# A transformer block on one core: another order of the work on all five engines around its first two trips, and another place for the turned row maximum

**Profiler page.** One profiled execution on the slowest core, in us unless ns is written; L12 is line 12 of the kernel. 1 busy time (PEld: TensorE's weight loads), 2 busy tenths in 40 slices (PEclk: granted clock), 3 DMA queues, 4 the chain that ended last, 5 costly groups with the idle time before them and its releaser, 6 DMA issues.

```text
span 459.3 us, 8915 instructions
## 1 busy us (share of the span) xinstructions
PE 392.8 (86%) x3254; PEld 304.6 (66%) x3254; DVE 329.6 (72%) x649; ACT 187.5 (41%) x311; POOL 200.6 (44%) x261
## 2 busy tenths in 40 slices
PE   2476777788998999999999999899999799977774
PEld 1365565556876788668876887588758577755563
DVE  7897577755988588877887798769884956495243
ACT  3861231063328332743166324823382318316322
POOL 5248135145407741575238442845263415324313
PEclk9999789799999999999999999999999999999989
DMA  6800190049005510381009100930064005400000
GB/s 203 277 0 1 47 117 24 2 61 102 1 0 72 71 47 0 49 93 46 0 18 121 46 0 2 114 48 0 4 86 76 2 1 70 73 23 4 1 23 24
DMA packets 23075, 22.39 MB, mean 49 GB/s; under 512 B 2947, under 2 KB 22531, under 8 KB 23043
## 3 DMA queue, kind: packets, MB, share of 16 engines
q1 hardware_dynamic: 23046, 21.99, 29.1%
HBM read 7.08 MB, written 2.10 MB: 20 GB/s over the span
## 4 chain that ended last, share of the span: by engine, by line
PE 46%; DVE 27%; issue 9%; POOL 8%; ACT 6%; DMA 1%; SPq 0%; POOLq 0%; DVEq 0%; ACTq 0%
PE ffn_ps L1144 13%; PE ffn_side L1158 7%; DVE h L739 4%; DVE stats L728 3%; PE att_ps L1168 3%; DVE nmax L832 3%; PE att_ps L1175 3%; PE att_side L1273 3%; PE att_side L1115 3%; ACT pexp L560 3%; POOL rstd L378 2%; PE ffn_side L1107 2%; DVE up L777 2%; PE att_side L1242 2%; DVE nmax L835 2%
## 5 line engine op out<-in xcount | busy, mean ns | idle before, releaser
L394 POOL TENSOR_TENSOR hid_lo<-hid,hid_hi 128x512 f16<-128x512 f32 x64 | 74.5, 1169 | 68.7 <-ACT hid_hi L533 68.4
L777 DVE SCALAR_TENSOR_TENSOR up<-th,ffn_ps 128x512 f32<-128x512 f32 x64 | 43.7, 683 | 42.2 <-ACT th L528 25.1
L528 ACT ACTIVATE th<-ffn_ps,k_tanh 128x512 f32<-128x512 f32 x64 | 44.3, 693 | 70.5 <-PE ffn_ps L1144 70.4
L421 POOL TENSOR_SCALAR_AFFINE_SELECT pexp<-pexp 128x512 f32<-128x512 f32 x64 | 53.4, 861 | 30.3 <-ACT pexp L560 30.3
L1158 PE MATMUL ffn_side<-wd_q,hid_hi 128*128 128x256 f16 x256 | 60.0, 280 | 7.1 <-POOL hid_lo L394 6.9
L375 POOL TENSOR_SCALAR vs<-mv 128x2 f32<-128x2 f32 x32 | 6.5, 202 | 131.6 <-DVE mv L733 131.2
L1158 PE MATMUL ffn_side<-wd_q,hid_lo 128*128 128x256 f16 x256 | 59.8, 279 | 0.0
L533 ACT CAST hid_hi<-hid 128x512 f16<-128x512 f32 x64 | 40.0, 624 | 37.3 <-DVE hid L782 31.5
L560 ACT ACTIVATE pexp<-att_ps 128x1024 f32<-128x1024 f32 x64 | 48.9, 827 | 5.0 <-PE att_ps L1224 4.8
L782 DVE SCALAR_TENSOR_TENSOR hid<-up,ffn_ps 128x512 f32<-128x512 f32 x64 | 43.7, 683 | 6.1 <-PE ffn_ps L1144 3.3
L832 DVE TENSOR_REDUCE nmax<-att_ps 128x4 f32<-128x1024 f32 x32 | 38.8, 1214 | 2.3 <-PE att_ps L1192 2.1
(11 more groups left out here) (172 smaller groups left out, 870.0 us busy)
## 6 DMA issues: line engine op xcount, KB each, us to landing
w_f<-parts SPq DMA_DIRECT2D x48, 128.0 KB, 4.7
q_even<-parts SPq DMA_DIRECT2D x24, 128.0 KB, 4.3
k_even<-parts SPq DMA_DIRECT2D x24, 128.0 KB, 5.4
xin<-in_x SPq DMA_DIRECT2D x8, 256.0 KB, 2.7
out<-x SPq DMA_DIRECT2D x8, 256.0 KB, 2.2
w_f<-in_w_up SPq DMA_DIRECT2D x1, 1024.0 KB, 8.8
w_f<-in_w_gate SPq DMA_DIRECT2D x1, 1024.0 KB, 10.9
w_f<-in_w_down SPq DMA_DIRECT2D x1, 1024.0 KB, 13.4
```

The source lines that it names most:

```text
L394: g.tensor_tensor(hid_lo[:, 2 * u:2 * u + 2], hid[:, u % 2], hid_hi[:, 2 * u:2 * u + 2], ALU.subtract).then_inc(s_hlo[f], 1)
L421: g.affine_select(out=blocks, in_=blocks, compare_op=ALU.is_ge, fill=0.0, base=0, pattern=[[0, HG], [1, P]], channel_multiplier=-1).then_i ...
L528: a.activation(th[:, u % 2], ffn_ps[2 * u % 3][:, :], ACT.Tanh, scale=k_tanh[:, 0:1]).then_inc(s_th[f], 1)
L777: v.scalar_tensor_tensor(up1[:, u % 2], th[:, u % 2], 1.0, ffn_ps[k % 3][:, :], ALU.add, ALU.mult).then_inc(s_up1[f], 1)
```

**Timings so far.**

| | before |
|---|---|
| time, median of 3 runs | 458.29 us (458.25 to 459.85) |
| the profiled execution's own time | 461.0 us |
| its span | 459.3 us |
| PE busy | 392.8 us, 86% |
| DVE busy | 329.6 us, 72% |
| POOL busy | 200.6 us, 44% |
| ACT busy | 187.5 us, 41% |
| PE busy, 44 to 96 us (first and second trip) | 39.30 of 52.00 us |
| PE busy, 206 to 256 us (steady trips) | 47.92 of 50.00 us |
| granted PE clock in these two stretches | 0.84 and 1.00 |

**Task.**

```python
x = x + lru(layernorm(x))       # complex linear recurrence of 32 states, plus D * input
x = x + ffn(layernorm(x))       # silu(up) * gate, then down; 256 -> 1024 -> 256
x = x + attention(layernorm(x)) # 16 heads of 16, causal softmax, biases
x = x + ffn(layernorm(x))       # the same weights as above

def ternary_quant(w):
    scale = mean(abs(w)) + 1e-8
    return clip(round(w / scale), -1, 1) * scale
```

**Modification.** No arithmetic is added or taken away. On POOL the two quarters of the down weight that it quantises come ahead of the first norm of the trip, and the skip of sequence 1 is split around a `hidden_low`. On ACT the signs for those quarters are made ahead of the copy of norm 1.

```diff
-def skip(q, apart=False):
+def skip_products(q):
     pool.wait_ge(s_h[0], q + 1)
...
         g.tensor_tensor(xd[:, t], h[0][:, t], d_b[:, :], ALU.mult).then_inc(s_dh, 1)
-    if apart:
-        pool.wait_ge(s_rec, q * 2 + 2)
+def skip_sums(q):
     for t in range(TT):
...
+def skip(q):
+    skip_products(q)
+    skip_sums(q)
 def hidden_low(f, q, u):
...
 def quantise_down(u):
     pool.wait_ge(s_half, 1)
-    pool.wait_ge(s_sgn[2], u + 1)
+    pool.wait_ge(s_sgn[2], u - 1)
     at = slice(2 * u, 2 * u + 2)
...
 pool.wait_ge(s_maps, 16 * len(maps))
-skip(0, apart=True)
+skip_products(0)
+pool.wait_ge(s_rec, 2)
+skip_sums(0)
 norm_rstd(1, 0)
 def first_trip():
+    quantise_down(2)
+    quantise_down(3)
     norm_rstd(0, 1)
-    for u in (2, 3):
-        quantise_down(u)
-        hidden_low(0, 0, u - 2)
+    hidden_low(0, 0, 0)
+    skip_products(1)
+    hidden_low(0, 0, 1)
+    skip_sums(1)
     hidden_low(0, 0, 2)
     hidden_low(0, 0, 3)
-    skip(1)
     norm_rstd(2, 0)
...
     hidden_low(0, 1, 0)
+    skip(2)
 def second_trip():
...
         hidden_low(0, 1, u)
-    skip(2)
     norm_rstd(2, 1)
```

```diff
-def biased(q, m):
+def biased(q, m, src=None):
     act.wait_ge(s_qk, q * 2 + m + 1)
+    src = att_ps[:, m] if src is None else src
     for t in range(KD):
-        ins = a.activation(qk[:, m * KD + t], att_ps[:, m, t * T:(t + 1) * T], ACT.Identity,
+        ins = a.activation(qk[:, m * KD + t], src[:, t * T:(t + 1) * T], ACT.Identity,
                            bias=(bq4, bk_c)[m][:, t:t + 1], scale=(HD ** -0.5, 1.0)[m])
...
 def max_turned(q):
     act.wait_ge(s_mt, q + 1)
-    a.copy(nmax_t[:, :], att_side[0:3 * H, 0:P].bitcast(BF16)).then_inc(s_ms, 1)
+    a.copy(nmax_t[:, :], att_ps[0:3 * H, 2, 0:P].bitcast(BF16)).then_inc(s_ms, 1)
 def exp(q, k):
...
 magnitudes(2)
+sign(2, 2)
+sign(2, 3)
 copy_hT(1, 0)
...
 def first_trip():
     tanh(0, 0, 0)
-    sign(2, 2)
-    sign(2, 3)
     tanh(0, 0, 1)
...
     biased(0, 1)
+    copy_hT(0, 2)
     tanh(0, 1, 0)
...
 def second_trip():
-    copy_hT(0, 2)
     swiglu(0, 1, (2, 3))
...
     copy_hT(2, 1)
+    biased(1, 0, ffn_ps[0][:, :, :].rearrange("p a t -> p (a t)"))
     max_turned(0)
-    biased(1, 0)
+    biased(1, 1, ffn_ps[1][:, :, :].rearrange("p a t -> p (a t)"))
     copy_hT(1, 2)
-    biased(1, 1)
     exp(0, 0)
     exp(0, 1)
-    tanh(0, 2, 0)
     exp(0, 2)
     copy_heads(0, 0)
+    tanh(0, 2, 0)
     exp(0, 3)
```

```diff
 def quantise(m, us):
     for u in us:
-        dve.wait_ge(s_sgn[m], u + 1 if m == 2 else 1)
+        dve.wait_ge(s_sgn[m], u + 3 if m == 2 else 1)
         if m == 2:
...
 quantise(0, (2,))
+threshold(1)
 normalise(1, 0, x1)
+dve.wait_ge(s_tot, 3)
+link(v.tensor_scalar(wscale[:, 2:3], att_ps[:, 2, 0:1], 1.0 / (D * FE), Q_EPS, ALU.mult, ALU.add))
+v.tensor_scalar(whalf[:, 2:3], wscale[:, 2:3], 0.5, None, ALU.mult).then_inc(s_half, 1)
 quantise(0, (3,))
-threshold(1)
 quantise(1, (0,))
...
 quantise(1, (1, 2, 3))
-dve.wait_ge(s_tot, 3)
-link(v.tensor_scalar(wscale[:, 2:3], att_ps[:, 2, 0:1], 1.0 / (D * FE), Q_EPS, ALU.mult, ALU.add))
-v.tensor_scalar(whalf[:, 2:3], wscale[:, 2:3], 0.5, None, ALU.mult).then_inc(s_half, 1)
 dve.wait_ge(s_half, 1)
 def first_trip():
...
     normalise(1, 1, x1)
+    dve.wait_ge(s_x, 48)
+    moments(0, 2, xin)
     first_parts(0)
+    normalise(0, 2, xin)
     low(1, 1)
...
     take_v(0)
-    dve.wait_ge(s_x, 48)
-    moments(0, 2, xin)
-    normalise(0, 2, xin)
+    recurrence(2)
     hidden(0, 1, (1, 2, 3))
 def second_trip():
-    hidden(0, 1, (4, 5, 6, 7))
-    recurrence(2)
+    hidden(0, 1, (4, 5))
     row_max(0, 0)
+    hidden(0, 1, (6, 7))
     row_max(0, 1)
-    row_max(0, 2)
     dve.wait_ge(s_xbo, 1)
...
     moments(2, 1, x2)
+    row_max(0, 2)
+    normalise(2, 1, x2)
+    residual1(2)
     row_max(0, 3)
-    normalise(2, 1, x2)
     max_parts(0)
-    residual1(2)
     moments(1, 2, x1)
-    dve.wait_ge(s_x, 64)
-    moments(0, 3, xin)
     normalise(1, 2, x1)
-    low(1, 2)
     part0(1)
...
     part2(1)
+    low(1, 2)
+    dve.wait_ge(s_x, 64)
+    moments(0, 3, xin)
     hidden(0, 2, (0,))
```

```diff
-def project(q, m):
+def project(q, m, out=None):
     pe.wait_ge(s_hi[2], q + 1)
+    out = att_ps[:, m] if out is None else out
     for t in range(KD):
         for c in range(KD):
-            ins = t_.matmul(att_ps[:, m, t * T:(t + 1) * T], (wq_s, wk_s)[m][:, c, t * P:(t + 1) * P],
+            ins = t_.matmul(out[:, t * T:(t + 1) * T], (wq_s, wk_s)[m][:, c, t * P:(t + 1) * P],
                             hT[2][:, c], start=(c == 0), stop=(c == KD - 1))
...
     for t in range(TT):
-        ins = t_.transpose(att_side[0:3 * H, t * P // 2:(t + 1) * P // 2].bitcast(BF16),
+        ins = t_.transpose(att_ps[0:3 * H, 2, t * P // 2:(t + 1) * P // 2].bitcast(BF16),
                            nmax_p[:, t].rearrange("p a h -> p (a h)"), ident_b[:, :])
...
 total(1)
+total(2)
 transpose_norm(1, 0)
-total(2)
 def first_trip():
...
     project_v(0)
-    up_gate(0, 1, (0, 1, 2, 3))
+    transpose_norm(0, 2)
+    up_gate(0, 1, (0, 1, 2))
+    input_maps(2)
+    up_gate(0, 1, (3,))
 def second_trip():
-    transpose_norm(0, 2)
-    up_gate(0, 1, (4, 5, 6, 7))
-    input_maps(2)
+    up_gate(0, 1, (4, 5))
     scores(0, 0, 0)
+    up_gate(0, 1, (6, 7))
+    scores(0, 1, 0)
     down(0, 1, 0)
-    scores(0, 1, 0)
+    down(0, 1, 1)
+    output_map(2)
     scores(0, 2, 0)
-    down(0, 1, 1)
+    transpose_norm(2, 1)
     scores(0, 3, 0)
-    output_map(2)
-    transpose_norm(2, 1)
-    pe.wait_ge(s_x1, 3)
+    project(1, 0, ffn_ps[0][:, :, :].rearrange("p a t -> p (a t)"))
     turn_max(0)
-    pe.wait_ge(s_max, N2 - 1)
-    project(1, 0)
+    project(1, 1, ffn_ps[1][:, :, :].rearrange("p a t -> p (a t)"))
     transpose_norm(1, 2)
-    project(1, 1)
-    up_gate(0, 2, (0,))
-    pe.wait_ge(s_qkb, 4)
     logits_t(0, 0, 0)
...
     weigh_v(0, 1)
+    pe.wait_ge(s_x1, 3)
+    pe.wait_ge(s_qkb, 4)
+    up_gate(0, 2, (0,))
+    logits_t(0, 3, 0)
     up_gate(0, 2, (1,))
-    logits_t(0, 3, 0)
     weigh_v(0, 2)
...
     project(b + 1, 0)
-    if rec:
-        pe.wait_ge(s_x1, b + 3)
     turn_max(b)
...
     up_gate(1, b - 1, (3, 4))
-    if rec:
-        pe.wait_ge(s_hi[2], b + 2)
-        transpose_norm(1, b + 2)
     pe.wait_ge(s_qkb, b * 2 + 4)
...
     up_gate(1, b - 1, (5,))
+    if rec:
+        pe.wait_ge(s_hi[2], b + 2)
+        transpose_norm(1, b + 2)
+        pe.wait_ge(s_x1, b + 3)
+    up_gate(1, b - 1, (6,))
     logits_t(b, 1, odd)
-    up_gate(1, b - 1, (6,))
     weigh_v(b, 0)
...
     up_gate(1, b - 1, (7,))
```

More of the change, by code:

```diff
@@ L1379, in trip @@
                 up_gate(1, b - 1, (3, 4))
+                pe.wait_ge(s_qkb, b * 2 + 4)
+                logits_t(b, 0, odd)
+                up_gate(1, b - 1, (5,))
                 if rec:
@@ L1382, in trip @@
                     transpose_norm(1, b + 2)
-                pe.wait_ge(s_qkb, b * 2 + 4)
-                logits_t(b, 0, odd)
-                up_gate(1, b - 1, (5,))
+                    pe.wait_ge(s_x1, b + 3)
+                up_gate(1, b - 1, (6,))
                 logits_t(b, 1, odd)
-                up_gate(1, b - 1, (6,))
                 weigh_v(b, 0)
```

**Predicted.** PE was taken to bound the steady trips, chains between engines the preparation and second trip. The sum was 458.3 - 0.8 - 6.5 + 5.0 = 456.0 us, 8 times in 10 between 449.5 and 461.5.

**Outcome.**

| | before | after |
|---|---|---|
| time, median | 458.83 us (458.25 to 459.85, 4 runs) | 466.43 us (464.09 to 468.04, 4 runs) |
| span of the profiled execution | 459.3 us | 466.3 us |
| DVE adds the attention to sequence 0 (third residual), start | 114.35 us | 112.23 us |
| from there to the next sequence's, five trips with all parts | 48.30, 48.35, 48.36, 48.37, 47.59 us | 50.03, 49.83, 49.84, 49.84, 48.96 us |
| the sixth trip and the last one | 47.02, 31.94 us | 47.39, 33.60 us |

What follows compares the result with a forecast made beforehand.

Steps and rivals of the forecast that it cites:

- The steady term: Steady trips: PE's later turning of norm 1 moves ACT's copy back about 1.1 us; five trips lose 5.0 us.
- I take 6.5 us as gained, all on the path: Second trip: PE's waits for norm 0, row maximum and norm 2, 7.0 us together, yield 6.5 us despite hidden steps.
- The preparation: Before the trips: DVE's 2.42 us wait for POOL's `hid_lo` is freed, then up and gate matmuls bind; 0.8 us gained.
- The named way to the other side: Second trip gains only 2 us, steady trips lose 5.5, ending at 461 us; slower by over 0.5% had chance 0.27.

**Why the prediction was wrong.**

The prediction was 456 us, from 449.5 to 461.5, faster by 0.8 us in the preparation and 6.5 in the second trip and slower by 5.0 in five steady trips. Measured were 466.43 us, 1.62% slower.

- **Main cause: the steady trip.** PE turns norm 1 behind the first logits and one more group of up and gate matmuls, while ACT still copies norm 1 before the first exponential. ACT then stands 2.87 us for the transpose with the first logits ready, and the delay runs over exponential, tanh and DVE's list back to PE. A trip takes 49.84 instead of 48.36 us, and the five trips with all parts lose 7.53 us. This order of PE put alone into the kernel before gives 467.13 us and trips of 49.70 us. The changed kernel with PE's old steady order put back gives 460.51 us and trips of 48.46 us, and with the exponential put ahead of the copy in ACT's list 460.15 us and trips of 48.41 us.
- **The steady term had the right mechanism and sign, and was too small.** The prediction moved the copy back by 1.1 us and let the trips recover a little, 5.0 us in five. The copy and the exponential moved by 1.35 us against the turned maximum: PE's logits now wait 0.36 us for the transfer of that maximum, and this wait stood in no term. The trip grew by 1.48 us and nothing was recovered: behind its wait for DVE's `up` at 199.15 us PE has no idle time of note up to 230 us.
- **The step that failed is "I take 6.5 us as gained, all on the path".** It added up PE's three waits of the second trip (2.54, 2.07 and 2.38 us) and took nearly their sum. After the change there were three waits of 2.43, 2.06 and 2.44 us, two with other releasers: a hidden step behind the recurrence that was moved up, and the transfers that stack the keys, issued from 58.65 us where they were issued from 58.74 before. Those transfers were not in the sum, since nothing had waited for them. From 58 us to the third residual, with which the attention of sequence 0 ends, PE was idle for 11.28 us before and 11.37 after, so no wait was gained on the whole. With POOL's skip of sequence 2 put back behind its other work, a path of nearly the same length, this residual came only 0.35 us earlier, and PE waited for the key transfers as before.
- **The 2.12 us that the third residual came earlier are PE's clock.** With idle time as before, it was the matmuls that got shorter: the granted clock was 1.00 instead of 0.87 up to the first logits, which came 4.76 us earlier, and 0.83 instead of 1.00 behind them, where 2.64 us were lost again. In the kernel before, this residual came at 114.35 us; with the changed second trip at 112.23 in this execution, at 113.66 with PE's old steady order put back, and at 117.20 with ACT's list altered, both of which change nothing up to there. Whether the new order makes the clock hold or fall stays open: no run tried it.
- **All of the change but the steady order is worth nothing that was measured.** With PE's steady order put back, preparation, second trip and new bank gave a ratio of 1.003 to the kernel before (0.9995 to 1.0065); with ACT's list altered instead, 1.0005 (0.9974 to 1.0036).
- **The preparation was expected to give 0.8 us and gave 0.11**, read at the first query projection. POOL's quantising left the chain, but beside it DVE's three quantising steps took 3.36 instead of 2.07 us, which the sum left out.
- **The named way to the other side came nearest, and in part by luck.** It had the second trip's gain shrink to 2 us, because hidden steps wait behind the recurrence, and the steady trips lose in full, and ended at 461 us. The steady trips lost 7.53 us instead of its 5.5. The gain did shrink to about 2 us in the profiled execution, but that was the clock; the hidden step was one of three new waits. The profiled execution holds another 1.66 us from its last trip, where PE's clock fell; it is the slowest of the four, and the median need not hold them.

**What to carry to other kernels.**

An instruction that one engine does later is late for every engine that has its consumer ahead of other work in an in-order list: walk those lists before moving it, and move the consumer with it. The waits on a chain are no sum of gains; for each one that goes, look for what would have ended next, transfers above all that nothing waits for yet. Before an order is credited with a gain, compare the engine's idle and busy time over the same work: here the idle time stayed and the clock differed. Work moved into another engine's idle time is free only if it doesn't slow the neighbour that it now runs beside.

**What had not been expected of the hardware.**

- The same program up to the first steady trip ended its second trip at 112.23, 113.66 and 117.20 us in three executions (the changed kernel, and the ones with PE's and with ACT's steady list altered), and its first logits came at 91.86, 93.28 and 97.04 us. In the slowest, PE's granted clock was 0.55 and 0.59 in the four-microsecond stretches from 84 and 88 us, in which the changed kernel had 1.00; that one fell to 0.65 and 0.50 from 92 and 96 us. In the 4 us from 80 us PE had been busy for 2.58 in the slowest and for 1.55 in the changed kernel, but for 2.71 in the third, which kept 1.00 up to 92 us: this stretch alone does not tell them apart. A gain of 2 us there can't be read from one trace.
- In the changed kernel's last trip the output projection ran at a granted clock of 0.54, most of it at the lower level of 1.2 GHz, and took 3.63 us, where it took 1.99 in the other five traces:

```profile
438.05 3.63 PE L1283 MATMUL att_side<-wo_s,oT 128*128 128x256 f32 x8 [0.67 <-ACT oT L576]
```

Up to this row that trip keeps the same distances as before, and with the steady lists altered in any of the three ways it took 31.95 us.
- With POOL's skip put back, the last of the key transfers, the last of twelve issued in a row, landed 8.5 us after its issue, where the median of the key transfers is 5.1 us over that kernel.
